# One block for the attention, MLP and hop stages of a two-layer graph network

### What is the reference?

```python
nx = _ln(x, ln1_g, ln1_b)                      # attention stage
q, k, v = nx @ wq + bq, nx @ wk + bk, nx @ wv + bv      # split into 8 heads
bias = where(adj > 0, 0.1 * adj * adj, -inf)
attn = softmax(q @ k.T / sqrt(32) + bias)
x1 = x + (attn @ v) @ wo + bo
n2 = _ln(x1, ln2_g, ln2_b)                     # MLP stage
x2 = x1 + gelu(n2 @ w1 + b1) @ w2 + b2
q, k, v = x2 @ Wq.T + bq, x2 @ Wk.T + bk, x2 @ Wv.T + bv   # hop stage
pros = softmax(where(adj == 0, -16384.0, q @ k.T))
z = v
for _ in range(4):
    z = 0.9 * (pros @ z) + 0.1 * v
out = _ln(x2 + z, gamma, beta)
```

### What does the change do?

One `Block` is opened around all three stages, and the three of the stages are dropped. Six semaphores of attention are made outside of it, so that the MLP's engines can wait on them. Each MLP engine gets the waits that its first work needs: the weight loads and the first down product wait for the last addition of the attention stage, ScalarE for the residual additions, VectorE for the bias and the scores, each weight refill for the last projection. The order of some tile allocations changes, so that tiles which are written early lie where nothing is still in use. No arithmetic changes.

```diff
--- before.py
+++ after.py
@@ -64,6 +64,8 @@
         engine.sem_inc(passed, 1)
 
     with outer:
+
+        block = outer.enter_context(nc.Block())
         bank = [outer.enter_context(nc.psum_tensor(f"bank{i}", [128, 512], F32)) for i in range(8)]
         acts = sb(outer, "acts", [128, GROUPS * GF])
         cols = sb(outer, "cols", [128, NCOLS])
@@ -113,6 +115,12 @@
             return rows[:, ROWS.index(name), :]
 
 
+        x1_added = sem("x1_added")
+        att_split = sem("att_split")
+        bias_ready = sem("bias_ready")
+        resid_ready = sem("resid_ready")
+        a_scores_ready = sem("scores_ready")
+        a_proj_ready = sem("proj_ready")
         m_dve_waits = sem("m_dve_waits")
         m_pool_waits = sem("m_pool_waits")
         m_stats_ready = sem("m_stats_ready")
@@ -290,19 +298,17 @@
                 pool_waits = sem("pool_waits")
                 adj_loaded = [sem(f"adj_loaded{i}") for i in range(2)]
                 bias_parts = sem("bias_parts")
-                bias_ready = sem("bias_ready")
-                resid_ready = sem("resid_ready")
                 stats_ready = sem("stats_ready")
                 moments_ready = sem("moments_ready")
                 var_ready = sem("var_ready")
                 rstd_ready = sem("rstd_ready")
                 normed = sem("normed")
-                proj_ready = sem("proj_ready")
+                proj_ready = a_proj_ready
                 hi_ready = sem("xnT_hi_ready")
                 lo_ready = sem("xnT_lo_ready")
                 proj_copied = sem("proj_copied")
                 v_copied = sem("v_copied")
-                scores_ready = sem("scores_ready")
+                scores_ready = a_scores_ready
                 round_masked = sem("round_masked")
                 exp_done = sem("exp_done")
                 pt_ready = sem("pt_ready")
@@ -311,9 +317,7 @@
                 shares_ready = sem("a_shares_ready")
                 normalised = sem("a_normalised")
                 att_hi_ready = sem("att_hi_ready")
-                att_split = sem("att_split")
                 wo_ready = sem("wo_ready")
-                x1_added = sem("x1_added")
 
                 def loaded(g, par):
 
@@ -322,7 +326,6 @@
 
                 PERIODS = range(-1, GROUPS + 2)
 
-                block = s.enter_context(nc.Block())
 
                 @block.sync
                 def _(sp):
@@ -970,10 +973,11 @@
         def mlp_phase():
             s = ExitStack()
             with s:
+
+                raw = [sb(s, f"raw{i}", [128, KH, F]) for i in range(3)]
                 hid = [sb(s, f"hid{i}", [128, GN]) for i in range(RING)]
                 hid_hi = [sb(s, f"hid_hi{i}", [128, GN], F32R) for i in range(RING)]
                 hid_lo = [sb(s, f"hid_lo{i}", [128, GN], F32R) for i in range(RING)]
-                raw = [sb(s, f"raw{i}", [128, KH, F]) for i in range(3)]
                 acc = bank[6:8]
 
                 raw_loaded = [sem(f"raw_loaded{i}") for i in range(3)]
@@ -993,10 +997,10 @@
                 def group_acts(g):
                     return acts[:, bass.ds(g * GF, GF)]
 
-                block = s.enter_context(nc.Block())
 
                 @block.sync
                 def _(sp):
+                    sp.wait_ge(x1_added, GROUPS * 2)
                     for i, w in enumerate((hwq, hwk, hwv)):
                         sp.dma_start(raw[i][:, :, :], w.rearrange("(k p) n -> p k n", p=128))\
                             .then_inc(raw_loaded[i], 16)
@@ -1028,6 +1032,9 @@
                         pe.wait_ge(hid_split, g * MC + m + 1)
                         if m == 0 and not early:
                             pe.wait_ge(x2_added, g * 2)
+                        elif m == 0:
+                            pe.wait_ge(att_split, GROUPS * G)
+                            pe.wait_ge(x1_added, GROUPS * 2)
                         r = m % RING
                         for j in range(G):
                             for n, (w, a) in enumerate(products(w2_s, (hid_hi[r], hid_lo[r]))):
@@ -1073,6 +1080,7 @@
                                 nc.scalar.activation(xnT[0][:, half, :], tr[half][:, :], ACT.Copy)\
                                     .then_inc(h_hi_ready, 1)
 
+                    act.wait_ge(resid_ready, GROUPS)
                     run(act, group)
 
                 @block.vector
@@ -1107,24 +1115,21 @@
                     def refill_weight(i):
                         hi, lo = (wq_s, wk_s, wv_s)[i]
                         dve.wait_ge(raw_loaded[i], 16)
+                        dve.wait_ge(a_proj_ready, GROUPS * 8)
                         nc.vector.tensor_copy(hi[:, :, :], raw[i][:, :, :]).then_inc(raw_hi_ready, 1)
                         dve.wait_ge(raw_hi_ready, i + 1)
                         nc.vector.tensor_tensor(lo[:, :, :], raw[i][:, :, :], f32(hi[:, :, :]),
                                                 ALU.subtract).then_inc(raw_split, 1)
 
+                    dve.wait_ge(bias_ready, GROUPS)
+                    dve.wait_ge(a_scores_ready, GROUPS * 2)
                     run(dve, group)
 
 
         def hop_phase():
             s = ExitStack()
             with s:
-                adj_sb = [sb(s, f"h_adj_sb{i}", [128, G, N], I32) for i in range(2)]
-                keep = [sb(s, f"keep{i}", [128, G, N]) for i in range(2)]
-                fill = [sb(s, f"fill{i}", [128, G, N]) for i in range(2)]
                 xsT = xnT
-                qT = [sb(s, f"h_qT{i}", [128, KH, GN]) for i in range(2)]
-                kT = [sb(s, f"h_kT{i}", [128, KH, GN]) for i in range(2)]
-                z0 = [sb(s, f"z0{i}", [128, G, F]) for i in range(2)]
                 z0_part = [sb(s, f"z0_part{i}", [128, G, F]) for i in range(2)]
                 resid = [sb(s, f"resid{i}", [128, G, F]) for i in range(2)]
                 probs = [sb(s, f"h_probs{i}", [128, PAIR, H, N]) for i in range(2)]
@@ -1135,6 +1140,13 @@
                 zT = [sb(s, f"zT{i}", [128, PAIR, KH * N]) for i in range(2)]
                 z = [sb(s, f"z{i}", [128, PAIR, F]) for i in range(2)]
                 y = [[sb(s, f"y{i}{p}", [128, PAIR, F]) for p in range(2)] for i in range(2)]
+
+                adj_sb = [sb(s, f"h_adj_sb{i}", [128, G, N], I32) for i in range(2)]
+                keep = [sb(s, f"keep{i}", [128, G, N]) for i in range(2)]
+                fill = [sb(s, f"fill{i}", [128, G, N]) for i in range(2)]
+                qT = [sb(s, f"h_qT{i}", [128, KH, GN]) for i in range(2)]
+                kT = [sb(s, f"h_kT{i}", [128, KH, GN]) for i in range(2)]
+                z0 = [sb(s, f"z0{i}", [128, G, F]) for i in range(2)]
                 score_bank, lin = bank[0:4], bank[4:6]
                 chain_bank = bank[6:8]
 
```

### Where does the old version spend its time?

How to read it: one execution, slowest core, us unless ns; L and a number is a source line. 1 busy time by engine, 2 the same in 40 slices (tenths; PEclk the granted TensorE clock), 3 DMA queues, 4 the chain that set the end, 5 groups by cost and what they waited for, 6 DMA issues and landing times. The chain is left out here.

```text
span 1245.5 us, 36899 instructions
## 1 busy us (share of the span) xinstructions
PE 1189.5 (96%) x13372; PEld 1028.2 (83%) x13372; DVE 1004.0 (81%) x3874; ACT 811.8 (65%) x2787; POOL 631.6 (51%) x551
## 2 busy tenths in 40 slices
PE   7899999999998899999999999899999999999985
PEld 6777877777787799999999999688888888888874
DVE  6888888888885677677677675579999999999996
ACT  1888888897896222222222222588888888888883
POOL 5777777777762212112112110266666666666663
PEclk9899999999998999999999999999999999999999
DMA  5001011010000000000000000100001001001001
GB/s 199 27 27 53 28 29 50 27 53 27 28 2 2 26 1 0 0 0 0 0 0 0 0 0 1 35 11 28 28 28 36 28 28 45 28 28 37 19 20 44
DMA packets 15179, 31.78 MB, mean 26 GB/s; under 512 B 1584, under 2 KB 4400, under 8 KB 15024
## 3 DMA queue, kind: packets, MB, share of 16 engines
q1 hardware_dynamic: 12336, 25.96, 6.4%
q10 hardware_dynamic: 2688, 3.81, 0.9%
HBM read 21.38 MB, written 8.39 MB: 24 GB/s over the span
## 5 line engine op out<-in xcount | busy, mean ns | idle before, releaser
L1066 ACT ACTIVATE hid<-bank,b_folded 128x512 f32<-128x512 f32 x128 | 87.9, 689 | 246.4 <-PE bank L174 246.4
L670 ACT ACTIVATE probs<-probs,least 128x128 f32<-128x128 f32 x512 | 198.5, 394 | 49.4 <-DVE least L772 49.2
L1241 POOL TENSOR_TENSOR h_probs<-h_probs,shares 128x512 f32<-128x512 f32 x128 | 133.1, 1040 | 143.1 <-DVE shares L1583 141.6
L1458 ACT ACTIVATE h_probs<-h_probs,h_least 128x128 f32<-128x128 f32 x512 | 198.6, 399 | 5.1 <-DVE h_least L1571 5.1
L390 POOL TENSOR_TENSOR probs<-probs,a_shares 128x512 f32<-128x512 f32 x128 | 132.4, 1042 | 59.4 <-DVE a_shares L799 59.3
L1036 PE MATMUL bank<-w_hi,hid_hi 128*128 128x256 f32 x512 | 146.6, 286 | 4.4 <-DVE hid_lo L1087 4.4
L1085 DVE CAST hid_hi<-hid 128x512 fp32r<-128x512 f32 x128 | 85.2, 665 | 76.4 <-ACT hid L1066 76.4
L1036 PE MATMUL bank<-w_hi,hid_lo 128*128 128x256 f32 x512 | 145.5, 284 | 0.0
L1036 PE MATMUL bank<-w_lo,hid_hi 128*128 128x256 f32 x512 | 145.5, 284 | 0.0
L1329 PE MATMUL bank<-h_probsT,z 128*32 128x128 f32 x4096 | 129.1, 275 | 5.3 <-DVE z L1597 4.3
L1571 DVE CUSTOM_DVE_ANT_0 h_probs<-bank,fill 128x128 f32<-128x128 f32 x512 | 117.9, 285 | 9.5 <-DVE bank L1557 6.1
(11 more groups left out here) (139 smaller groups left out, 3537.6 us busy)
## 6 DMA issues: line engine op xcount, KB each, us to landing
xin<-x_in SPq DMA_DIRECT2D x16, 512.0 KB, 3.8
out<-y SPq DMA_DIRECT2D x32, 256.0 KB, 2.0
adj_sb<-adj_in SPq DMA_DIRECT2D x16, 256.0 KB, 4.2
h_adj_sb<-adj_in SPq DMA_DIRECT2D x16, 256.0 KB, 2.9
acts<-w ACTq DMA_DIRECT2D x2, 1024.0 KB, 12.0
rows<-vec_rows ACTq DMA_DIRECT2D x1, 640.0 KB, 7.0
acts<-wq ACTq DMA_DIRECT2D x1, 256.0 KB, 4.7
acts<-wk ACTq DMA_DIRECT2D x1, 256.0 KB, 5.0
```

Of the source, the lines that this page charges most:

```text
L670: last = nc.scalar.activation(probs[pair][:, j, h, :], probs[pair][:, j, h, :], ACT.Exp, scale=-1.0, bias=least[pair][:, j, h:h + 1], accu ...
L1066: nc.scalar.activation(hid[m % RING][:, :], bank[m % RING][:, :], ACT.Gelu, bias=b1_folded[:, m:m + 1]).then_inc(gelu_done, 1)
L1241: nc.gpsimd.tensor_tensor(part, part, shares[slot % 2][:, :, :].unsqueeze(3) .broadcast_to([128, PAIR, KH, N]), ALU.mult).then_inc(normali ...
L1458: last = nc.scalar.activation(probs[pair][:, j, h, :], probs[pair][:, j, h, :], ACT.Exp, scale=-1.0, bias=least[pair][:, j * H + h:j * H + ...
```

### How fast was the old version?

| | |
|---|---|
| time, median of 3 | 1245.35 us (1244.52 to 1245.62) |
| profiled execution, own time | 1247.42 us |
| its span | 1245.5 us |
| granted TensorE clock, mean | 0.985 |
| PE busy | 1189.5 us (96%) |
| DVE busy | 1004.0 us (81%) |
| ACT busy | 811.8 us (65%) |
| POOL busy | 631.6 us (51%) |

### What was expected?

TensorE was taken to bound the kernel where the change acts. The borders' 2.6 + 0.3 us, 4.6 us with the clock kept, gave 1245.35 - 4.6 = 1240.8, or 1242.4 if it falls; 1241.0 was taken, range 1239.8 to 1243.2.

### Did it help?

About level: a run takes 0.29% less time than it did.

| | before | after |
|---|---|---|
| time, median, taken side by side | 1244.52 us (11 runs, 1242.24 to 1245.62) | 1240.84 us (11 runs, 1235.43 to 1243.18) |
| ratio after / before | | 0.9971, 95% interval 0.9962 to 0.9980 |
| profiled execution, own time; its span | 1247.42; 1245.5 us | 1241.87; 1239.9 us |
| granted clock, mean | 0.985 | 0.987 |
| PE / DVE / ACT / POOL busy | 1189.5 / 1004.0 / 811.8 / 631.6 us | 1187.5 / 1004.0 / 812.7 / 632.0 us |

The account below looks back on a forecast made before the run.

Parts of the forecast that it names:

- What holds TensorE at the first border: Attention to MLP: table load, gelus and cast wait behind the barrier; without it the first down product starts 2.6 us sooner.
- The second border: MLP to hop stage: the projection's operand is ready before the barrier, so dropping it saves 0.3 to 0.5 us.
- the first mask: Hop stage start: the mask loads much earlier, but the scores didn't wait for its keep tile, so it gives nothing.
- The clock: Behind the first border: with about 1.9 us idle the clock probably isn't lowered, saving 1.7 us; six or seven in ten.
- The sum: Whole kernel: 2.6 + 0.3 = 2.9 us saved, or 4.6 us with the clock kept.
- The other side: Last MLP group: mask work meets casts, adjacency load meets weight loads; TensorE stalls 6 us beyond savings, about 1248; slower 0.04.
- A gain there should reach the end: Both borders: TensorE time saved should show in the total, because nothing behind is paced by another engine.

### Why was the prediction right in time and wrong in one term?

The main cause of the measured outcome, 1244.52 to 1240.84 us, is the border between attention and MLP: without its barrier TensorE starts the first down product 2.12 us after its last attention product instead of 4.72, 2.60 us sooner. With that barrier alone dropped the kernel took 1239.88 against 1243.9 us (ratio 0.9964, 0.9953 to 0.9976); with only the barrier between MLP and hop stage dropped, 1243.62 against 1243.9 us (0.9999, 0.9986 to 1.0011).

- **What holds TensorE at the first border: right.** The prediction said that ScalarE's table load and gelus wait for a barrier that they don't need, and that the cast would then start right behind VectorE's last attention addition, 2.6 us sooner for the down product. The traces show 2.60 us. The gelu's part was tested: with the barrier gone but the gelu made to wait for that addition, 0.95 us of it came back (gap 3.07 us, from the start of the last attention product to that of the first down product). The rest wasn't taken apart by a run; by the rows it is the table load, 1.28 us, the first cast, 0.64 us before beside GpSimd's addition and 0.42 after, and about 0.15 us for the meeting of the engines, an estimate by what is left. The table load now runs from 396.35 to 397.63, under TensorE's work. The prediction had TensorE make the up products since 400 us; in the kernel before they start at 397.54 and the last ends at 406.06, which still leaves the gelus in time: in the changed kernel the last one ends at 403.87, ahead of the last attention product at 404.30. The Trainium skill, page "ScalarE: Activation LUTs", section "What ACT_TABLE_LOAD costs", gives about 1283 ns for the load, and the row agrees. It adds about 1380 ns of drain for every switch; the gelu here starts 1.29 us after the load's start, so this trace shows none behind the load, and the next load, at 783.18, follows an activation that ends at 783.17 with none ahead of it.
- **The second border: right, and small.** Forecast 0.3 to 0.5 us, 0.48 us in the trace. It can't be seen in the time (with that barrier alone dropped the interval reaches from 1.7 us less to 1.4 us more). That the first mask, which is now made 40 us sooner, gives nothing also held.
- **The clock: the step that failed.** The prediction said that the clock, at half its level behind the border before, would probably stay up after only 1.9 us of idle time, and booked 1.7 us for it in the sum of 4.6. The idle time was 1.84 us and the clock fell all the same, in both traces of the changed kernel (0.53 and 0.52 in 2 us; 24 products in 4.48 and 4.47 us against 2.97 at full clock). The term's size was a little off too: the fall costs these 24 products 1.5 us. And it was the wrong one to add to the total. In the kernel before, filling the idle time with matmuls kept the clock at 1.00 and won 1.5 us at the spot, and the whole took 1243.72 against 1244.21 us, ratio 1.0007 (0.9993 to 1.0021), no gain. The same filling in the changed kernel gave a ratio of 0.9975, against 0.9971 and 0.9968 without it. With only the first barrier dropped the clock stayed up after the same 1.84 us, in the one trace taken.
- **The sum.** The terms that hold make 2.60 + 0.48 = 3.08 us. That lies inside the measured 2.5 to 4.7 us, and the forecast of 4.4 us does so too, but for a wrong reason. That the absolute 1241.0 came so close to 1240.84 us is in part luck: the two terms that hold give 1242.3 from the 1245.35 us it started from. The kernel before, taken side by side with the changed one over eleven runs, had a median of 1244.52 us, 0.8 us lower than its first three, and the clock term covered the rest. The measured middle, 3.6 us, is 0.5 us above the sum of the borders, and the kernel with the first barrier alone dropped gained more than its 2.6 us (3.0 to 5.8 us); whether that is more than spread, a share of the clock after all for instance, stays open.
- **The other side: didn't come.** The feared collisions in the MLP (GpSimd's mask work beside VectorE's casts, the adjacency load beside the weight loads) would show in the MLP's length. It is 365.80 us before and 365.79 after. No row stood behind the 6 us that they were given.
- **"A gain there should reach the end": true of the gap at the first border, not shown for the clock.** Why 1.5 us won by a kept clock is missing in the total stays open. The MLP isn't the place: it takes 365.80 us either way. The hop stage behind it isn't fixed: from its first projection to the end of the span it took 462.7 us in the trace of the kernel before and 465.5 with the idle time filled, at a granted clock of 0.89 instead of 0.95 over its first 32 us. In the changed kernel it took 464.2 us with the filling, and 463.1 and 464.1 without it. With one or two executions traced of each, this shows where the time can go, not that the kept clock causes it.

### What carries over to other kernels?

A barrier costs, beside the meeting itself, the work that stands behind it and could have run before it, on the engines that the bounding one waits for next: look for an engine that has long been idle (here ScalarE, 10.07 us) and whose first work behind the barrier, a table load above all, has its data already. Where the bounding engine's operands were ready and it went straight on, dropping the barrier gave 0.48 us. Gaps read off the rows came out as forecast here (2.6 and 0.3 to 0.5 us, against 2.60 and 0.48); a term for the clock behind a gap deserves a chance of its own and not a place in the sum, and one trace of each kernel can't judge a difference of 0.3%: here attention alone, whose arithmetic did not change, differed by 2.9 us between the two.

### What did the runs show of the hardware?

- The clock behind a border doesn't follow from the idle time alone. With the barrier, after 4.45 and 4.44 us without a matmul, it fell in both traces (24 products in 4.46 and 5.14 us). After 1.84 us it fell in two of three, after 2.79 us it stayed up in the one trace taken. Filled with matmuls the gap left it at 1.00 in both. Where it fell, the lowest stretch of 2 us had 0.50 to 0.53, which is the lower of its two levels, 1.2 GHz of 2.4, all or nearly all of the time. The Trainium skill, page "TensorE: Matmul & The Clock Gate", section "Why this matters for your kernels", advises to avoid long idle gaps between bursts of matmuls because the array goes back to the half rate. The filled gaps agree with it; the falls after 1.84 us show that a short gap doesn't protect the clock either.
- The same code takes different time in the same stage: attention ended between 400.96 and 407.21 us in eight traces, with a granted clock of 0.57 and 0.91 in the same 8 us of two of them. The MLP stage behind its first 24 down products, with TensorE always busy, repeated to 0.03 us.
- GpSimd's addition over 128x1024 elements holds up VectorE's cast. In the MLP stage of the kernel before the cast took 2.39 to 2.51 us all 15 times that it fell beside the addition and 0.39 to 0.43 us without it; the addition, which had begun first each time, took 2.39 to 2.40 us, and 2.39 us in the changed kernel at 392.29, with no such cast beside it. One cast beside it and one without (GpSimd, then VectorE, by the timeline):

```profile
444.83 2.40 POOL L1009 TENSOR_TENSOR acts<-acts,rows 128x1024 f32 x1 [3.20 <-DVE xn L157]
...
442.18 0.43 DVE L1085 CAST hid_hi<-hid 128x512 fp32r<-128x512 f32 x1 [1.45 <-ACT hid L1066]
...
445.00 2.51 DVE L1085 CAST hid_hi<-hid 128x512 fp32r<-128x512 f32 x1 [0.37 <-ACT hid L1066]
```

At the border the change moved that addition away from the first cast, which went from 0.64 to 0.42 us.
